# A graph network kernel: the last group of the last layer summed one half of the features behind the other

## The chip, the core and the metric

The kernel runs on one core of a Trainium2 chip. The metric is the device time of one execution in microseconds, as the median of several timed runs. A profile is one further execution, taken with the hardware profiler.

## What is computed

3125 nodes with 256 features each, and 50000 edges from `src` to `dst`, sorted by `dst`. The first layer (L0) sums weighted neighbours, multiplies by a matrix and adds a bias; then a residual and a layer norm. The second part (L1) is the one that matters here: five rounds of the same step with one matrix W, a last residual, a layer norm.

```python
agg = segment_sum(x[src], dst); agg = agg / maximum(deg, 1)[:, None]
h = 0.1 * x0 + 0.9 * agg
out = relu(h @ W)              # five times, x = out of the round before
x = layernorm(x1 + out)        # x1: the result of L0, after its layer norm
```

## The kernel before

The edges are turned into a dense matrix of counts, `adj`, which stays in SBUF in f16. A layer's sum over neighbours is then a dense product of `adj` with the features. Features are split into a high and a low f16 part (`xs[..., 0, :]` and `xs[..., 1, :]`), as are `hT` and the matrix W (`w1s`), and the products of the parts are added in PSUM.

The last stage of the program runs five layers of seven groups. A group is 448 columns, that is 448 destination nodes. For each group TensorE goes over the 25 blocks of 128 source nodes; in each block it issues two half-feature sums (k = 0 and 1, 128 features each) of two parts: 100 matmuls of 128x448 at L1038, into one PSUM bank for each k (banks 0 to 3, in turn between two groups). The last matmul of each k, in block 24, raises `agg_done`.

VectorE then takes, for each k, the sum times the factors of the mean (L859, `mean`) and adds `x0T` (L861). ScalarE copies that to f16 (L611, `hT` high part), VectorE subtracts to get the low part (L867), and `mean_lo` is raised. Within the sums of the next group, at block 8, TensorE runs `make_blocks` for the group before: for each finished block of 128 nodes six matmuls of 128x256 at L1012 (two k by three products of parts), into banks 5, 6 and 7 in turn.

In the last layer VectorE adds the relu of each block to `h` (L881), waits until all of a group's blocks are added, and runs `layernorm`: statistics of each block (L785), their combination (L788), the square root on ScalarE (L583), some small steps, the normalisation (L801). SP stores the group's rows (L385) and the last part of a block (L387). For the last group no next group follows: `make_blocks` waits for `mean_lo` of both halves after the loop.

Each engine runs its own instructions in the order in which the code is written; between engines there are only semaphores. There is no scheduler.

Of the kernel before, what the change touches and what calls it, by code (L numbers as in the profile page):

```python
# [4 lines left out]
def gnn_resnorm_kernel(  # L5
# [48 lines left out]
    G = 5  # L54
# [241 lines left out]
    def group_blocks(g):  # L296

        done, known = min(NB, (g + 1) * GW // P) if g < NG - 1 else NB, g * GW // P
        return [(b, b * P - g // 2 * 2 * GW) for b in range(known, done)]

    def hT_free(layer, g):

# [7 lines left out]
    with nc.Block() as block:  # L310
# [197 lines left out]
        def _(act):  # L508
# [93 lines left out]
            for layer in range(LAYERS):  # L602
                for g in range(NG):
                    n = layer * NG + g
                    at_ = g % 2 * GW
                    if n >= 2:

                        act.wait_ge(out_done, hT_free(layer, g))
                    for k in range(KC):
                        act.wait_ge(meant, 2 * n + k + 1)  # L610
                        nc.scalar.activation(hT[:, k, 0, at_:at_ + GW], x0T[:, k, :], ACT.Copy).then_inc(mean_hi, 1)  # L611
                    if layer < LAYERS - 1:
                        for b, _ in group_blocks(g):
                            act.wait_ge(out_done, layer * NB + b + 1)
                            nc.scalar.activation(xs[:, (layer + 1) % 2, b, 0, :], ps[:, ZL + b % NZL, 0:D],  # L615
                                                 ACT.Relu).then_inc(x_hi, 1)
                    else:
                        deviation(NB // G + g + 1, len(group_blocks(g)))

        @block.vector  # L620
        def _(dve):
# [159 lines left out]
            def layernorm(blocks, n):  # L781

                w = len(blocks)
                for j, b in enumerate(blocks):
                    last = nc.vector.bn_stats(stat[:, j, :], h[:, b, :])  # L785
                link(last)
                for j, b in enumerate(blocks):
                    last = nc.vector.bn_aggr(mean_var[:, b, :], stat[:, j, :])  # L788
                link(last)
                nc.vector.tensor_scalar(ln[:, 0, 0:w], mean_var[:, blocks[0]:blocks[0] + w, 1], EPS, None,  # L790
# [39 lines left out]
            dve.wait_ge(l0_added, count(l0_added, NB * NPAIR))  # L830
            nc.vector.memset(ones16_layers[:], 1.0).then_inc(ones_made, 1)
            for n in range(NB // G):
                layernorm(range(n * G, (n + 1) * G), n + 1).then_inc(x1_ready, 1)
                if n > 0:
                    x1_lo(n - 1)
                else:
                    dve.wait_ge(w1_copied, 1)
                    nc.vector.tensor_tensor(out=w1s[:, :, 1, :], in0=w1, in1=w1s[:, :, 0, :],
                                            op=ALU.subtract).then_inc(w1_split, 1)
            x1_lo(NB // G - 1)  # L840

            for layer in range(LAYERS):
                for g in range(NG):
# [8 lines left out]
                    else:  # L852
                        dve.wait_ge(inv_loaded, 16 * (n - NG + 1))
                    dve.wait_ge(x0T_loaded, 16 * (n + 1))
                    for k in range(KC):
                        dve.wait_ge(agg_done, 2 * n + k + 1)
                        if k > 0:
                            dve.wait_ge(meant, 2 * n + k)
                        link(nc.vector.tensor_tensor(out=mean[:], in0=ps[:, AGG + n % 2 * 2 + k, 0:GW], in1=inv[:],  # L859
                                                     op=ALU.mult))  # L860
                        nc.vector.tensor_tensor(out=x0T[:, k, :], in0=x0T[:, k, :], in1=mean[:],  # L861
                                                op=ALU.add).then_inc(meant, 1)
                    if n >= 2:
                        dve.wait_ge(out_done, hT_free(layer, g))
                    for k in range(KC):
                        dve.wait_ge(mean_hi, 2 * n + k + 1)
                        nc.vector.tensor_tensor(out=hT[:, k, 1, at_:at_ + GW], in0=x0T[:, k, :],  # L867
                                                in1=hT[:, k, 0, at_:at_ + GW], op=ALU.subtract).then_inc(mean_lo, 1)
                    blocks = [b for b, _ in group_blocks(g)]
                    if layer < LAYERS - 1:  # L870
                        for b in blocks:
                            dve.wait_ge(x_hi, (layer + 1) * NB + b + 1)
                            nc.vector.scalar_tensor_tensor(  # L873
                                out=xs[:, (layer + 1) % 2, b, 1, :], in0=ps[:, ZL + b % NZL, 0:D], scalar=0.0,
                                in1=xs[:, (layer + 1) % 2, b, 0, :], op0=ALU.max, op1=ALU.subtract).then_inc(x_lo, 1)
                    else:
                        if g == 0:
                            dve.wait_ge(x1_loaded, 16)
                        for b in blocks:
                            dve.wait_ge(out_done, layer * NB + b + 1)  # L880
                            nc.vector.scalar_tensor_tensor(  # L881
                                out=h[:, b, :], in0=ps[:, ZL + b % NZL, 0:D], scalar=0.0, in1=h[:, b, :],
                                op0=ALU.max, op1=ALU.add).then_inc(out_added, 1)
                        dve.wait_ge(out_added, blocks[-1] + 1)
                        layernorm(blocks, NB // G + g + 1).then_inc(normed, 1)

        @block.tensor
        def _(pe):
# [106 lines left out]
            def sum_degrees(g):  # L995
# [4 lines left out]
                    last = nc.tensor.matmul(ps[:, DEGB, 0:GW], ones16_layers[:], part, start=(n == 0), stop=(n == 2))  # L1000
                last.then_inc(deg_summed, 1)

            def make_blocks(layer, g):
                for b, at_ in group_blocks(g):
                    if layer < LAYERS - 1 or b < NZL:
                        pe.wait_ge(x_lo, (layer + 1) * NB + max(b + 1 - NZL, 0))
                    else:
                        pe.wait_ge(out_added, b + 1 - NZL)
                    n = 0
                    for k in range(KC):  # L1010
                        for a, c in ((0, 0), (0, 1), (1, 0)):
                            last = nc.tensor.matmul(ps[:, ZL + b % NZL, 0:D], hT[:, k, a, at_:at_ + P], w1s[:, k, c, :],  # L1012
                                                    start=(n == 0), stop=(n == 3 * KC - 1))
                            n += 1
                    last.then_inc(out_done, 1)

            for layer in range(LAYERS):
                for g in range(NG):
                    n = layer * NG + g
                    if n >= 2:  # L1020
                        pe.wait_ge(meant, 2 * (n - 1))
                    for b in range(NB):
                        if layer == 0 and b == (4 if g == 1 else 20) and g > 0:
                            sum_degrees(0 if g == 1 else g)
# [11 lines left out]
                        for k in range(KC):  # L1036
                            for c in range(2):
                                last = nc.tensor.matmul(ps[:, AGG + n % 2 * 2 + k, 0:GW], xs[:, layer % 2, b, c, k * P:(k + 1) * P],  # L1038
                                                        adj[:, g * GH:(g + 1) * GH, b, :],
                                                        start=(b == 0 and c == 0), stop=(b == NB - 1 and c == 1),  # L1040
                                                        skip_group_check=True)
                            if b == NB - 1:
                                last.then_inc(agg_done, 1)
                        if n == 0:
                            if b >= 2:
                                pe.wait_ge(x0_copied, b - 1)
# [1 line left out]
                                last = nc.tensor.transpose(ps[:, X0B[b % 2], k * P:(k + 1) * P],  # L1048
                                                           h[:, b, k * P:(k + 1) * P], identf[:])
                            last.then_inc(x0_turned, 1)  # L1050
            pe.wait_ge(mean_lo, 2 * NG * LAYERS)
            make_blocks(LAYERS - 1, NG - 1)


# [20 lines left out]
```

## Time and profile before

| what | value |
|---|---|
| median of 3 timed runs | 1568.14 us (1567.46 to 1568.4) |
| profiled execution, its own time | 1569.72 us |
| its span | 1568.0 us |
| TensorE busy, matmuls | 1419.0 us, 91% |
| VectorE busy | 964.4 us, 62% |
| ScalarE busy | 590.9 us, 38% |
| mean granted clock of TensorE | 0.975 |

The span runs from the first to the last instruction; the rest of the own time lies around it. Busy shares are averages over stages with different limits: the stages before the five layers share the load between engines, and in the layers TensorE is busy nearly all the time. In the views below, times are in us from the start of the span, PE is TensorE, PEld its weight loads, DVE VectorE, ACT ScalarE, and a name such as L1038 is a line of the kernel.

### The profile page before, as it was taken

To read this page: it belongs to the slowest core of one execution; us is meant where nothing else is said; L and a number is where in the kernel's file an instruction comes from. 1 tells how busy PE (TensorE), PEld (TensorE's weight loads), DVE (VectorE), ACT (ScalarE), POOL (GpSimd) and SP (SyncE) were. 2 spreads that over 40 slices of the span, in tenths; PEclk is the share of its full clock that TensorE was granted. 3 is DMA by queue.
4 is the path that set the end of the run, shared out by engine and by line. 5 is a ranking of instruction groups with operands and counts; after the bars stand their busy time and mean duration, and the time that the engine had idled before them with its cause. 6 is when DMAs were issued, how large, how long until landed. Compare 5 with 4: busy or idle time off the path is not lost.

```text
span 1568.0 us, 31862 instructions
## 1 busy us (share of the span) xinstructions
PE 1419.0 (91%) x8398; PEld 798.7 (51%) x8399; DVE 964.4 (62%) x2947; ACT 590.9 (38%) x1667; POOL 170.0 (11%) x703
## 2 busy tenths in 40 slices
PE   3777899999999989898479999999999999999996
PEld 2422455555555555455244555555555555555553
DVE  6566799999999999998847765222222212223444
ACT  1567777777767667674231110111110101110000
POOL 2422222222221111110000000000000000000000
PEclk9999999999999999999589999999999999999998
DMA  3000233323334344445340000111110011131013
GB/s 107 1 0 16 76 64 59 60 59 65 70 69 78 70 75 80 76 85 92 121 126 25 25 25 18 36 36 36 36 36 26 29 36 36 36 117 38 18 36 100
DMA packets 195483, 85.88 MB, mean 55 GB/s; under 512 B 168175, under 2 KB 194019, under 8 KB 194950
## 3 DMA queue, kind: packets, MB, share of 16 engines
q1 hardware_dynamic: 195334, 84.25, 22.7%
q8 instruction: 50, 0.82, 0.2%
q14 instruction: 99, 0.81, 0.2%
HBM read 31.85 MB, written 11.40 MB: 28 GB/s over the span
## 4 chain that ended last, share of the span: by engine, by line
PE 70%; DVE 11%; issue 8%; ACT 6%; DMA 2%; ACTq 1%; DVEq 1%; POOLq 0%; POOL 0%; SPq 0%
PE ps L1038 42%; PE ps L945 6%; PE ps L1012 5%; PE ps L948 5%; PE ps L942 5%; PE ps L965 5%; DVE h L751 3%; ACT lo_rows L531 2%; ACT wadj L544 2%; ACT adj L547 1%; DVE lo_rows L736 1%; DMA wadjT<-wadj 1%; DVE key_rows L738 1%; PE ps L477 1%; DVE lo_rows L742 1%
## 5 line engine op out<-in xcount | busy, mean ns | idle before, releaser
L1038 PE MATMUL ps<-adj,xs 128*128 128x448 f16 x3500 | 679.0, 354 | 12.7 <-DVE xs L808 12.7
L1038 PEld LDWEIGHTS ps<-adj,xs 128*128 128x128 f16 x3500 | 344.0, 98 | 325.9 <-issue 17.9
L965 PE MATMUL ps<-y,wadjT 128*128 (+2 forms) x1875 | 245.3, 279 | 13.6 <-DMA wadjT<-wadj 3.9
L942 PE MATMUL ps<-key_rows,lo_rows 128*128 128x400 f16 x658 | 221.1, 336 | 29.0 <-DVE key_rows L738 19.2
L531 ACT ACTIVATE lo_rows<-lo_rows,scal 128x128 f16<-128x128 f16 x658 | 231.4, 398 | 29.9 <-DVE lo_rows L736 29.6
L945 PE MATMUL ps<-key_rows,lo_rows 128*128 128x400 f16 x658 | 222.0, 337 | 22.8 <-ACT lo_rows L531 12.4
L859 DVE TENSOR_TENSOR mean<-ps,inv 128x448 f32<-128x448 f32 x70 | 43.7, 625 | 310.9 <-PE ps L1038 306.7
L611 ACT ACTIVATE hT<-x0T 128x448 f16<-128x448 f32 x70 | 40.4, 577 | 488.6 <-DVE x0T L861 488.6
L948 PE MATMUL ps<-key_rows,lo_rows 128*128 128x400 f16 x658 | 220.4, 335 | 1.1 <-DVE lo_rows L742 0.2
L965 PEld LDWEIGHTS ps<-y,wadjT 128*128 128x128 f16 (+1 forms) x1875 | 178.2, 100 | 83.2 <-issue 25.3
L751 DVE TENSOR_TENSOR h<-ps,h 128x512 f32<-128x512 f32 (+1 forms) x325 | 204.5, 659 | 12.1 <-PE ps L965 12.1
L738 DVE TENSOR_SCALAR key_rows<-iota_key,scal 128x400 f16<-128x400 f16 x658 | 208.2, 316 | 0.2 <-issue 0.2
L442 POOL TENSOR_TENSOR scal<-tab,win_key 128x4 f32 (+1 forms) x658 | 146.1, 225 | 513.7 <-ACT lo_rows L531 329.6
L736 DVE TENSOR_SCALAR lo_rows<-iota_lo,scal 128x128 f16<-128x128 f16 x658 | 162.9, 248 | 55.6 <-PE ps L948 26.9
L544 ACT ACTIVATE wadj<-ps 128x400 f16<-128x400 f32 x196 | 98.8, 504 | 161.4 <-PE ps L948 150.9
L534 ACT ACTIVATE lo_rows<-lo_rows,scal 128x128 f16<-128x128 f16 x329 | 129.4, 393 | 0.0
L724 DVE TENSOR_TENSOR wadj<-ps,wadj 128x400 f16<-128x400 f32 x196 | 111.3, 568 | 12.4 <-ACT wadj L544 11.2
L942 PEld LDWEIGHTS ps<-key_rows,lo_rows 128*128 128x128 f16 x658 | 64.2, 98 | 106.7 <-issue 50.4
L945 PEld LDWEIGHTS ps<-key_rows,lo_rows 128*128 128x128 f16 x658 | 64.2, 98 | 101.3 <-ACT lo_rows L531 71.5
L873 DVE SCALAR_TENSOR_TENSOR xs<-ps,xs 128x256 f16<-128x256 f32 x100 | 42.5, 425 | 110.4 <-ACT xs L615 110.4
L547 ACT ACTIVATE adj<-ps 128x400 f32 (+1 forms) x196 | 97.5, 498 | 0.0
L1012 PE MATMUL ps<-w1s,hT 128*128 128x256 f16 x750 | 89.1, 275 | 3.9 <-DVE hT L867 3.8
(119 smaller groups left out, 691.4 us busy)
## 6 DMA issues: line engine op xcount, KB each, us to landing
x0T<-x0T_scratch SPq DMA_DIRECT2D x35, 448.0 KB, 3.8
inv<-inv_scratch SPq DMA_DIRECT2D x28, 224.0 KB, 3.8
wadjT<-wadj SPq DMA_TRANSPOSE x200, 2.7
x_scratch<-h SPq DMA_DIRECT2D x5, 640.0 KB, 2.9
x0T_scratch<-x0T_ring SPq DMA_DIRECT2D x25, 128.0 KB, 2.1
h<-x_scratch SPq DMA_DIRECT2D x1, 3200.0 KB, 11.4
h<-in_x SPq DMA_DIRECT2D x1, 3072.0 KB
adj_scratch<-adj SPq DMA_DIRECT2D x1, 1600.0 KB, 5.7
```

The costliest lines, as they stand in the source:

```text
L442: nc.gpsimd.tensor_tensor(out=scal[:, s, q, :], in0=tab[:, chunk + q, :], in1=win_key[:, w, :], op=ALU.subtract).then_inc(scal_ready[s][q], 1)
L531: nc.scalar.activation(rows[:, q, 1, :], rows[:, q, 0, :], ACT.Copy, scale=scal[:, s, q, 2:3]).then_inc(wh_made[s][q], 1)
L544: nc.scalar.activation(wadj[slot][:, :, 0, bass.ds(column, WIN)], ps[:, WGT + side, 0:NB * WIN].rearrange("p (b j) -> p b j", j=WIN), ACT. ...
L736: nc.vector.tensor_scalar(rows[:, q, 0, :], iota_lo[:], scal[:, s, q, 1:2], None, ALU.is_equal).then_inc(lo_made[s][q], 1)
L738: nc.vector.tensor_scalar(key_rows[s][:, q], iota_key[:], scal[:, s, q, 0:1], None, ALU.is_equal).then_inc(key_made[s][q], 1)
L751: nc.vector.tensor_tensor(out=h[:, 2 * q:2 * q + n, :], in0=ps[:, L0B + q % 4, 0:n * D].rearrange("p (b c) -> p b c", c=D), in1=h[:, 2 * q ...
L942: nc.tensor.matmul(ps[:, CNT + side, 0:NB * WIN], lo_rows[s][:, q, 0, :], keys, start=first, stop=True, skip_group_check=True)
L945: nc.tensor.matmul(ps[:, WGT + side, 0:NB * WIN], lo_rows[s][:, q, 1, :], keys, start=first, stop=True, skip_group_check=True)
L948: nc.tensor.matmul(ps[:, WGT + side, 0:NB * WIN], lo_rows[s][:, q, 2, :], keys, start=False, stop=True, skip_group_check=True).then_inc(ro ...
L965: last = nc.tensor.matmul(to, wadjT[p % SLOTS][0:rows, b - PIECES[p][0], a, :], y[0:rows, d * 2 + c, :], start=(n == 0), stop=(n == 2))
L1012: last = nc.tensor.matmul(ps[:, ZL + b % NZL, 0:D], hT[:, k, a, at_:at_ + P], w1s[:, k, c, :], start=(n == 0), stop=(n == 3 * KC - 1))
L1038: last = nc.tensor.matmul(ps[:, AGG + n % 2 * 2 + k, 0:GW], xs[:, layer % 2, b, c, k * P:(k + 1) * P], adj[:, g * GH:(g + 1) * GH, b, :], ...
```

## The change

The sums of the last group (n = 34) are no longer issued block by block with both halves: TensorE goes over all 25 blocks for k = 0, then over all 25 for k = 1. The products of the group before stay behind 32 sums (block 8 of both halves before, block 16 of k = 0 now). The last products are issued by halves: three for each of the four blocks with k = 0, then three for each with k = 1, each half behind its own `mean_lo`. VectorE makes the low part of a half (`low_half`) right behind that half's L861 in this group, and behind both in all others. In the last group the statistics of a block stand behind its addition, not behind all additions. Two edits reach all groups without changing what is computed: the wait for `out_done` that protects `hT` stands ahead of the means, and block 24 uses PSUM bank 4 in place of 5.

VectorE at the end of its program, from the means of the last group on; before (`mean`, `x0T` and `hT` are made once for each half, `h` is the output row block, `stat` its statistics):

```order
L859 TENSOR_TENSOR mean<-ps,inv 128x448 [waits agg_done,x0T_loaded,inv_loaded]
L861 TENSOR_TENSOR x0T<-x0T,mean 128x448 [waits dve_chain]
L859 TENSOR_TENSOR mean<-ps,inv 128x448 [waits meant,agg_done]
L861 TENSOR_TENSOR x0T<-x0T,mean 128x448 [waits dve_chain]
L867 TENSOR_TENSOR hT<-x0T,hT 128x448 [waits mean_hi,out_done]
L867 TENSOR_TENSOR hT<-x0T,hT 128x448 [waits mean_hi]
L881 SCALAR_TENSOR_TENSOR h<-ps,h 128x256 [waits out_done] x4
L785 BN_STATS stat<-h 128x6 [waits out_added]
L785 BN_STATS stat<-h 128x6 x3
L788 BN_AGGR mean_var<-stat 128x2 [waits dve_chain]
```

And the same place now:

```order
L871 TENSOR_TENSOR mean<-ps,inv 128x448 [waits out_done,agg_done,x0T_loaded,inv_loaded]
L873 TENSOR_TENSOR x0T<-x0T,mean 128x448 [waits dve_chain]
L862 TENSOR_TENSOR hT<-x0T,hT 128x448 [waits mean_hi]
L871 TENSOR_TENSOR mean<-ps,inv 128x448 [waits meant,agg_done]
L873 TENSOR_TENSOR x0T<-x0T,mean 128x448 [waits dve_chain]
L862 TENSOR_TENSOR hT<-x0T,hT 128x448 [waits mean_hi]
L892 SCALAR_TENSOR_TENSOR h<-ps,h 128x256 [waits out_done]
L897 BN_STATS stat<-h 128x6 [waits out_added]
...
L789 BN_AGGR mean_var<-stat 128x2 [waits dve_chain]
```

The low part of half 0 has moved ahead of the mean of half 1, and addition and statistics alternate, four times each, where four additions stood ahead of four statistics.

TensorE at the end of its program, behind the last products of the group before; before:

```order
L1038 MATMUL ps<-adj,xs 128x448 x68
L1012 MATMUL ps<-w1s,hT 128x256 [waits out_added,mean_lo]
L1012 MATMUL ps<-w1s,hT 128x256 x5
L1012 MATMUL ps<-w1s,hT 128x256 [waits out_added]
L1012 MATMUL ps<-w1s,hT 128x256 x5
...
L310 UNCONDITIONAL_BRANCH
```

And now:

```order
L1041 MATMUL ps<-adj,xs 128x448 x68
L1023 MATMUL ps<-w1s,hT 128x256 [waits out_added,mean_lo]
L1023 MATMUL ps<-w1s,hT 128x256 x2
L1023 MATMUL ps<-w1s,hT 128x256 [waits out_added]
L1023 MATMUL ps<-w1s,hT 128x256 x2
L1023 MATMUL ps<-w1s,hT 128x256 [waits out_added]
L1023 MATMUL ps<-w1s,hT 128x256 x5
L1023 MATMUL ps<-w1s,hT 128x256 [waits mean_lo]
L1023 MATMUL ps<-w1s,hT 128x256 x11
```

The counts of matmuls are the same, 100 sums and 24 products; the wait for the second half stands in the middle of the products, behind twelve of them.

The diff, cut where it only renames the bank or moves a line:

```diff
+    def z_bank(b):
+
+        return ZL + b % NZL if b < NB - 1 else DEGB
...
                 for j, b in enumerate(blocks):
-                    last = nc.vector.bn_stats(stat[:, j, :], h[:, b, :])
-                link(last)
...
+
+                    def low_half(k):
+                        dve.wait_ge(mean_hi, 2 * n + k + 1)
+                        nc.vector.tensor_tensor(out=hT[:, k, 1, at_:at_ + GW], in0=x0T[:, k, :],
+                                                in1=hT[:, k, 0, at_:at_ + GW], op=ALU.subtract).then_inc(mean_lo, 1)
+
+                    if n >= 2:
+                        dve.wait_ge(out_done, hT_free(layer, g))
                     for k in range(KC):
                         dve.wait_ge(agg_done, 2 * n + k + 1)
                         if k > 0:
@@ -860,18 +872,17 @@
                                                      op=ALU.mult))
                         nc.vector.tensor_tensor(out=x0T[:, k, :], in0=x0T[:, k, :], in1=mean[:],
                                                 op=ALU.add).then_inc(meant, 1)
-                    if n >= 2:
-                        dve.wait_ge(out_done, hT_free(layer, g))
-                    for k in range(KC):
-                        dve.wait_ge(mean_hi, 2 * n + k + 1)
-                        nc.vector.tensor_tensor(out=hT[:, k, 1, at_:at_ + GW], in0=x0T[:, k, :],
-                                                in1=hT[:, k, 0, at_:at_ + GW], op=ALU.subtract).then_inc(mean_lo, 1)
+                        if n == LAYERS * NG - 1:
+                            low_half(k)
+                    if n < LAYERS * NG - 1:
+                        for k in range(KC):
+                            low_half(k)
...
+                            if g == NG - 1:
+                                dve.wait_ge(out_added, b + 1)
+                                last = nc.vector.bn_stats(stat[:, b - blocks[0], :], h[:, b, :])
+                        if g < NG - 1:
+                            dve.wait_ge(out_added, blocks[-1] + 1)
+                            for j, b in enumerate(blocks):
+                                last = nc.vector.bn_stats(stat[:, j, :], h[:, b, :])
+                        link(last)
                         layernorm(blocks, NB // G + g + 1).then_inc(normed, 1)
...
+            def make_half(b, at_, k):
+                for n, (a, c) in enumerate(((0, 0), (0, 1), (1, 0))):
+                    last = nc.tensor.matmul(ps[:, z_bank(b), 0:D], hT[:, k, a, at_:at_ + P], w1s[:, k, c, :],
+                                            start=(k == 0 and n == 0), stop=(k == KC - 1 and n == 2), skip_group_check=True)
+                return last
+
...
+            def aggregate(layer, g, b, ks):
+                n = layer * NG + g
+                for k in ks:
+                    for c in range(2):
+                        last = nc.tensor.matmul(ps[:, AGG + n % 2 * 2 + k, 0:GW], xs[:, layer % 2, b, c, k * P:(k + 1) * P],
+                                                adj[:, g * GH:(g + 1) * GH, b, :],
+                                                start=(b == 0 and c == 0), stop=(b == NB - 1 and c == 1),
+                                                skip_group_check=True)
+                    if b == NB - 1:
+                        last.then_inc(agg_done, 1)
 
...
                     if n >= 2:
                         pe.wait_ge(meant, 2 * (n - 1))
+                    if n == LAYERS * NG - 1:
+                        break
...
-            pe.wait_ge(mean_lo, 2 * NG * LAYERS)
-            make_blocks(LAYERS - 1, NG - 1)
+
+
+
+            layer, g = LAYERS - 1, NG - 1
+            for k in range(KC):
+                for b in range(NB):
+                    if k == 0 and b == 16:
+                        pe.wait_ge(mean_lo, 2 * (layer * NG + g))
+                        make_blocks(layer, g - 1)
+                    aggregate(layer, g, b, (k,))
+            last_blocks = group_blocks(g)
+            assert len(last_blocks) <= NZL + 1
+            for k in range(KC):
+                pe.wait_ge(mean_lo, 2 * (layer * NG + g) + k + 1)
+                for b, at_ in last_blocks:
+                    if k == 0 and b < NB - 1:
+                        pe.wait_ge(out_added, b + 1 - NZL)
+                    last = make_half(b, at_, k)
+                    if k == KC - 1:
+                        last.then_inc(out_done, 1)
 
 
 # ---- launch ----
```

## Rows read from the trace of the kernel before

**Rows 1.** The page: its span, and each engine's busy us, share of the span, instructions

```profile
span 1568.0 us, 31862 instructions
...
PE 1419.0 (91%) x8398; PEld 798.7 (51%) x8399; DVE 964.4 (62%) x2947; ACT 590.9 (38%) x1667; POOL 170.0 (11%) x703
```

**Rows 2.** The chain of waits, last 30 us: start us, us, engine, tile, line

```profile
1535.88 12.50 PE ps L1038 x66
...
1548.50 0.64 DVE mean L859
...
1549.89 0.64 DVE mean L859
...
1551.20 0.58 ACT hT L611
...
1551.81 0.64 DVE hT L867
...
1552.49 4.32 PE ps L1012 x24
...
1556.84 0.44 DVE h L881
...
1557.30 1.42 DVE stat L785 x4
...
1558.74 0.39 DVE mean_var L788 x4
...
1561.35 0.65 DVE h L801 x2
```

**Rows 3.** Windows: stretch, its us, busy us of each engine, PEclk, DMA share, GB/s

```profile
1548.80:1552.20 3.40, 0.00 (x0) 0.00 (x0) 3.12 (x6) 1.15 (x2) 0.00 (x0) 1.00 0.00 0
1552.25:1555.60 3.35, 3.10 (x15) 2.24 (x16) 0.94 (x3) 0.00 (x0) 0.00 (x0) 0.50 0.00 0
1555.70:1557.00 1.30, 1.10 (x10) 0.74 (x8) 0.58 (x2) 0.00 (x0) 0.00 (x0) 1.00 0.00 0
```

**Rows 4.** Timeline: start us, us, engine, line, operation, tiles, count; the group before the last

```profile
1514.18 19.08 PE L1038 MATMUL ps<-adj,xs 128*128 128x448 f16 x100
...
1531.49 0.60 SPq L376 DMA_DIRECT2D inv<-inv_scratch  x1
...
1533.10 2.78 PE L1012 MATMUL ps<-w1s,hT 128*128 128x256 f16 x24
1533.95 0.42 DVE L881 SCALAR_TENSOR_TENSOR h<-ps,h 128x256 f32<-128x256 f32 x1 [3.05 <-PE ps L1012]
...
1539.68 1.38 DVE L801 TENSOR_SCALAR h<-h,mean_var,rstd 128x256 f32<-128x256 f32 x4
```

**Rows 5.** One line's instructions: duration ns min/median/max, first and last start, forms

```profile
L1038 PE MATMUL ps<-adj,xs x102: 352/352/353, 1526.7 to 1548.4; 128*128 128x448 f16 x102
...
L1012 PEld LDWEIGHTS ps<-w1s,hT x24: 97/98/98, 1532.9 to 1535.5; 128*128 128x128 f16 x24
L1012 PE MATMUL ps<-w1s,hT x24: 272/273/273, 1533.1 to 1535.6; 128*128 128x256 f16 x24
```

**Rows 6.** DMA issues from 1530 to 1548: KB each, us to landing

```profile
inv<-inv_scratch SPq DMA_DIRECT2D x1, 224.0 KB, 4.0
```

**Rows 7.** Timeline of PE at two idle times, in brackets, earlier in the run

```profile
551.05 0.34 PE L942 MATMUL ps<-key_rows,lo_rows 128*128 128x400 f16 x1 [2.15 <-DVE key_rows L738]
...
638.41 0.34 PE L942 MATMUL ps<-key_rows,lo_rows 128*128 128x400 f16 x1 [2.06 <-DVE key_rows L738]
```

**Rows 8.** Windows behind these two idle times

```profile
551.00:553.00 2.00, 1.93 (x8) 0.78 (x9) 2.00 (x10) 1.84 (x6) 0.61 (x2) 0.78 0.75 32
638.40:640.40 2.00, 1.59 (x8) 0.72 (x9) 2.00 (x8) 1.39 (x6) 0.49 (x3) 1.00 0.20 34
```

**Rows 9.** Timeline: the first of the last four additions

```profile
1553.99 0.42 DVE L881 SCALAR_TENSOR_TENSOR h<-ps,h 128x256 f32<-128x256 f32 x1 [1.55 <-PE ps L1012]
```

**Rows 10.** Groups of instructions from 1526.85 on: busy us, mean ns of one

```profile
L785 DVE BATCH_NORM_STATS2 stat<-h 128x6 f32<-128x256 f32 x8 | 2.8, 415 | 0.1
```

More of the change, by code:

```diff
@@ L614, in _ @@
                             act.wait_ge(out_done, layer * NB + b + 1)
-                            nc.scalar.activation(xs[:, (layer + 1) % 2, b, 0, :], ps[:, ZL + b % NZL, 0:D],
+                            nc.scalar.activation(xs[:, (layer + 1) % 2, b, 0, :], ps[:, z_bank(b), 0:D],
                                                  ACT.Relu).then_inc(x_hi, 1)
@@ L784, in layernorm @@
                 for j, b in enumerate(blocks):
-                    last = nc.vector.bn_stats(stat[:, j, :], h[:, b, :])
-                link(last)
-                for j, b in enumerate(blocks):
                     last = nc.vector.bn_aggr(mean_var[:, b, :], stat[:, j, :])
@@ L832, in _ @@
             for n in range(NB // G):
+                for j in range(G):
+                    last = nc.vector.bn_stats(stat[:, j, :], h[:, n * G + j, :])
+                link(last)
                 layernorm(range(n * G, (n + 1) * G), n + 1).then_inc(x1_ready, 1)
@@ L873, in _ @@
                             nc.vector.scalar_tensor_tensor(
-                                out=xs[:, (layer + 1) % 2, b, 1, :], in0=ps[:, ZL + b % NZL, 0:D], scalar=0.0,
+                                out=xs[:, (layer + 1) % 2, b, 1, :], in0=ps[:, z_bank(b), 0:D], scalar=0.0,
                                 in1=xs[:, (layer + 1) % 2, b, 0, :], op0=ALU.max, op1=ALU.subtract).then_inc(x_lo, 1)
@@ L881, in _ @@
                             nc.vector.scalar_tensor_tensor(
-                                out=h[:, b, :], in0=ps[:, ZL + b % NZL, 0:D], scalar=0.0, in1=h[:, b, :],
+                                out=h[:, b, :], in0=ps[:, z_bank(b), 0:D], scalar=0.0, in1=h[:, b, :],
                                 op0=ALU.max, op1=ALU.add).then_inc(out_added, 1)
-                        dve.wait_ge(out_added, blocks[-1] + 1)
+                            if g == NG - 1:
[5 more added lines that the diff above has]
+                                last = nc.vector.bn_stats(stat[:, j, :], h[:, b, :])
+                        link(last)
                         layernorm(blocks, NB // G + g + 1).then_inc(normed, 1)
@@ L1008, in make_blocks @@
                         pe.wait_ge(out_added, b + 1 - NZL)
-                    n = 0
                     for k in range(KC):
[L1011 to L1014, printed above, removed]
+                        last = make_half(b, at_, k)
                     last.then_inc(out_done, 1)
+            def aggregate(layer, g, b, ks):
[8 more added lines that the diff above has]
+                        last.then_inc(agg_done, 1)
             for layer in range(LAYERS):
@@ L1035, in _ @@
                             pe.wait_ge(x_lo, layer * NB + (b + 1 if b > group_blocks(NG - 2)[-1][0] else 1))
[L1036 to L1043, printed above, removed]
+                        aggregate(layer, g, b, range(KC))
                         if n == 0:
@@ L1050, in _ @@
                             last.then_inc(x0_turned, 1)
-            pe.wait_ge(mean_lo, 2 * NG * LAYERS)
-            make_blocks(LAYERS - 1, NG - 1)
+            layer, g = LAYERS - 1, NG - 1
[12 more added lines that the diff above has]
+                        pe.wait_ge(out_added, b + 1 - NZL)
+                    last = make_half(b, at_, k)
+                    if k == KC - 1:
+                        last.then_inc(out_done, 1)
 _INS = ["x", "src", "dst", "edge_weight", "L0_gnn_W", "L0_gnn_b", "L1_gnn_W"]
```

## The prediction

> **What bounds the kernel now.** I read the busy table first: TensorE is busy for 91% of the span [rows 1], so over the whole run the kernel is a stream of matmuls. The change touches only the last group of the last layer, so the view that decides is the chain of waits over the last 30 us [rows 2]. The reader is to see there that TensorE's stream ends at 1548.38 (L1038, x66), that a serial piece of VectorE and ScalarE follows, then 4.32 us of products with W (L1012, x24), then the statistics and the normalisation on VectorE, to 1562.00, and then the store of the output, to the end of the span at 1568.0 [rows 1]. From 1548.4 on nothing overlaps anything: 10.3 us of the 19.6 us lie between the end of the sums and the start of L788, and that is where the edit works.
>
> Third, the windows with the granted clock [rows 3]: while TensorE idled from 1548.80 to 1552.20 the granted clock still stood at 1.00, but the products from 1552.25 to 1555.60 ran at 0.50, the 1.2 GHz level, and the rest from 1555.70 at 1.00. So the wait of 3.75 us ahead of L1012 also halves the speed of what comes after it.
>
> **The change part by part.** All sums are against the profiled execution: span 1568.0 us, own time 1569.72. The median of the timed runs, 1568.14, lies 1.58 below that, and I move the saving over unchanged.
>
> *Half 0 goes under the sums of half 1.* TensorE issues the same 100 sums and 24 products of the group before; only the order differs. Sums start every (19.08 - 0.352)/99 = 0.189 us [rows 4, 5]. The group before has its products after 32 sums, in both orders, and they end at 1535.7; 18 more sums finish half 0 at about 1535.72 + 18 x 0.189 + 0.35 = 1539.5. VectorE is then still in the layer norm of the group before, which ends at 1539.68 + 1.38 = 1541.06 [rows 4]. From there half 0 takes the steps of [rows 2] once: 0.64 (L859) + 0.64 (L861, as long as L867) + 0.58 (L611 on ScalarE) + 0.64 (L867) and some 0.03 between each two, 2.6 us, so its part of hT stands at about 1543.7, and the sums of half 1 end at 1548.4. The cover is 4.7 us. The later of the two transfers that half 0 needs was issued at 1531.49 and took 4.0 us [rows 4, 6], so it is there long before. Were this cover gone, half 0 would stand where it stands now, which is the third rival below.
>
> On the path after 1548.4 only the chain of half 1 is left. The two L859 rows start at 1548.50 and 1549.89, so half 0 takes 1.39 us out, and the wait of the last products ends at 1552.49 - 1.39 = 1551.10.
>
> *Products by halves.* The twelve of half 0 (four blocks by three) run right behind the sums: 12 x (2.78 - 0.273)/23 = 12 x 0.109 = 1.31 us [rows 4, 5], from about 1548.6 to 1549.9. They are hidden by VectorE's chain, and even at twice the duration they would end near 1551.2. TensorE then idles about 1.2 us instead of 3.75. Does the clock fall in that? Idles of 2.06 us (to 638.41) were followed by a granted clock of 1.00; one of 2.15 us (to 551.05) by a fall in the stretch behind it, which averages 0.78 [rows 7, 8]. An idle of 1.2 us is shorter than both; I take full speed for the twelve of half 1, and half speed as the other bound.
>
> When does the first addition start? At full speed the first addition of the group before starts 0.85 us after the first of its six products (1533.10 to 1533.95); three products fewer is 0.33 less, and a weight load of 0.10 (L1012 PEld, 98 ns) that is no longer ahead of time is added: 0.62 [rows 4, 5]. At half speed it started 1.50 after the wait's end (1552.49 to 1553.99); less 3 x 0.21, twice the row's spacing, that is 0.86 [rows 2, 9]. First addition: 1551.72 (bounds 1551.62, without the weight load, and 1551.96).
>
> *Statistics behind each addition.* At full speed a block is now done every 0.33 us, at half speed every 0.64; VectorE needs more than either, so it sets the pace, and TensorE's clock no longer matters after the first block. An addition followed by statistics that wait for it: 1556.84 to 1557.30, 0.46 from start to start. Statistics followed by an instruction that waits for nothing of VectorE: four take 1.42 with 0.415 for one, so (1.42 - 0.415)/3 = 0.33 from start to start [rows 2, 10]. The next addition reads PSUM, and no row shows such an addition behind statistics; bounds are 0.33 and, as if it waited too, 0.46; I take 0.35, near the row of the same engine without a wait. The last statistics end 0.42 after their start and L788 follows 0.02 later. So L788 starts at 1551.72 + 4 x 0.46 + 3 x 0.35 + 0.44 = 1555.05. It started at 1558.74: **3.69 us less**. Bounds: 1551.62 + 1.84 + 0.99 + 0.44 = 1554.89 (3.85 less) and 1551.96 + 1.84 + 1.38 + 0.44 = 1555.62 (3.12 less).
>
> On the price of those four waits the rows show 0.46 with a wait and 0.33 without, so 0.13 each. The Trainium skill (VectorE: DVE Perf Modes, The DRAIN you can't avoid) says that VectorE's next instruction waits for the pipeline to empty in any case, and that a semaphore after each instruction costs nothing more than one after the last. By that rule the four handovers would be 4 x 0.13 = 0.5 us cheaper, and the time 1563.9. The rows disagree with it here, so I give that result a chance of 0.03 inside the forecast's own.
>
> *What I cost at nothing.* The wait for out_done that now stands ahead of each group's L859 is met well before: the blocks that it asks for are multiplied within the current group's sums (1533.10, with the sums ending at 1548.4). Queued behind it are only the instructions that wait for the sums anyway. The statistics moved out of layernorm stand in the same place for all other groups. The last block's new bank (4 in place of 5) is not waited for: bank 5 would hold block 21 until its addition, which now needs half 1. SP's queue has the same rows in the same order; the last stores, which take the 6.0 us from 1562.00 to the end of the span [rows 1, 2], move forward as a whole.
>
> Sum: 1568.0 - 3.7 = 1564.3 us of span, 1566.0 for a profiled execution, **1564.5 us** as a median of timed runs, 0.23% less.
>
> **The rivals.** What a measurement of this kernel can tell from no change is about 0.2%, 3.1 us, so 1565.0 is the line. The forecast lies 0.5 us past it, and the timed runs spread over 0.9 us.
>
> 1. *The gain is a little smaller.* The clock falls in the 1.2 us of idle, and each addition waits behind the statistics for the full 0.46: 3.1 us less, 1565.0, on the line. For it: the fall after 2.15 us of idle [rows 8]. Against: the half speed costs at most 0.24 us, as VectorE sets the pace after it.
>
> 2. *Sums in one bank do not overlap: slower.* The sums took two banks by turns, two matmuls each; now 50 in a row add into one. A sum's duration is 0.352 and its spacing 0.189 [rows 4, 5]. If a matmul had to see the one before it written to the same bank, the 100 sums would cost up to 0.163 us more each, 16.3 us, and the time would be 1568.1 - 3.7 + 16.3 = 1580.7. It makes the kernel slower by over 0.2% from (3.1 + 3.7)/100 = 0.068 us per sum. Against it: six products in a row add into one bank, at 0.109 from start to start with a duration of 0.273 [rows 4, 5], so they overlap.
>
> 3. *Half 0 is not hidden.* If VectorE came to it only after the sums of half 1 (it would have to be 4.7 us late, or held by the moved wait), the products of half 1 would start at 1552.49 as before, at half speed: first addition at 1553.35, L788 at 1556.7, 2.0 us less, 1566.1. This is also the case in which the change does not do what it says; the order of the program speaks against it.
>
> **How the numbers follow.** Forecast 0.80, of which 0.05 falls short of the line by the spread of the runs; first rival 0.13; second 0.03; third 0.04. Faster by over 0.2%: 0.75. Within 0.2%: 0.05 + 0.13 + 0.04 = 0.22. Slower: 0.03. The range reaches from the greatest saving with half the spread of the runs (1568.14 - 3.85 - 0.5 = 1563.8, taken as 1563.7) to the third rival, 1566.1; only the second rival and the tails lie outside.
>
> **What would show it.** Right: the last row of the sums still ends at about 1548.4; L862 (the low half) of half 0 lies near 1543; half 1's products start at about 1551.1 with a granted clock of 1.00; four additions, each with its statistics behind it, 0.8 us apart; the first L789 (L788 before) near 1555.05. Wrong: sums spaced wider than 0.19 us (second rival); L862 of half 0 after 1548.4 (third); a granted clock of 0.50 at 1551, or more than 0.85 us from one addition to the next (first). A shift of anything ahead of 1526 would be a cost that I have not seen.

## The result and the profile after

| | before | changed kernel |
|---|---|---|
| median, first session, 10 runs each | 1568.17 us (1567.05 to 1570.34) | 1564.01 us (1561.27 to 1565.36) |
| ratio to before, 95% interval | | 0.9974 (0.9965 to 0.9984) |
| second session: 26 and 10 runs | 1567.73 us | 1564.13 us; 0.9978 (0.9969 to 0.9988) |
| profiled execution: own time, span | 1569.72, 1568.0 us | 1563.84, 1562.1 us |
| mean granted clock | 0.975 | 0.978 |

The kernel is faster by 4.2 and 3.6 us in the two sessions; 3.7 were forecast. The two spans differ by 5.9 us, which is more than either, so the first thing to settle is how much of that lies where the change is.

The page of the changed kernel, its span and engines (busy us, share of the span, instructions), answers to [rows 1]:

```profile
span 1562.1 us, 31862 instructions
...
PE 1415.4 (91%) x8398; PEld 796.9 (51%) x8399; DVE 964.6 (62%) x2947; ACT 590.5 (38%) x1667; POOL 168.3 (11%) x703
```

The timeline (start us, us, engine, line, operation, tiles, count) answers to [rows 4] and shows half 0 under the sums:

```profile
1530.81 2.78 PE L1023 MATMUL ps<-w1s,hT 128*128 128x256 f16 x24
...
1537.40 1.38 DVE L802 TENSOR_SCALAR h<-h,mean_var,rstd 128x256 f32<-128x256 f32 x4
1538.70 0.62 DVE L871 TENSOR_TENSOR mean<-ps,inv 128x448 f32<-128x448 f32 x1
...
1540.68 0.62 DVE L862 TENSOR_TENSOR hT<-x0T,hT 128x448 f16<-128x448 f32 x1 [0.70 <-ACT hT L615]
...
1546.29 1.47 PE L1023 MATMUL ps<-w1s,hT 128*128 128x256 f16 x12
...
1549.10 1.49 PE L1023 MATMUL ps<-w1s,hT 128*128 128x256 f16 x12 [1.34 <-DVE hT L862]
```

The products of the group before start at 1530.81; before, at 1533.10. So 2.3 of the 5.9 us lie ahead of this start, which stands behind 32 of the last group's sums in both kernels, and it moves from run to run: over the ten traces of this case it lies between 1529.59 and 1533.10, and the earliest is that of a kernel (the filler, below) that is the kernel before, unchanged, up to the end of the last sums. Most of the difference is there 1000 us earlier: the 431st matmul of one line (L942 before, L960 now) ends an idle time of TensorE at 460.63 before and at 458.20 now, at 458.13 with the filler, and at 459.59 in a second trace of the changed kernel. What makes it move these traces do not show. From here on I therefore measure the **tail**, from that start to the first combination of statistics (L788 before, L789 now): 1558.74 - 1533.10 = 25.64 before, 1552.92 - 1530.81 = **22.11** now, and 22.11 again in a second trace of the changed kernel. That is 3.53 us.

The chain of waits (start us, us, engine, tile, line) answers to [rows 2]:

```profile
1533.59 12.88 PE ps L1041 x68
...
1546.49 0.64 DVE mean L871
...
1547.81 0.58 ACT hT L615
...
1548.42 0.64 DVE hT L862
...
1549.10 0.52 PE ps L1023 x3
...
1549.64 0.43 DVE h L892
...
1550.10 0.43 DVE stat L897
...
1550.89 0.43 DVE stat L897
...
1552.92 0.39 DVE mean_var L789 x4
```

The reader is to see what is gone: one pair of L859 and L861, the 4.32 us of products as one piece, and the pile of four statistics. In their place stand one chain of half 1 (1546.49 to 1549.06), 0.52 us of products ahead of the first addition, and additions and statistics by turns, 0.79 us for a pair. The windows (stretch, its us, busy us of each engine, granted clock, DMA share, GB/s) answer to [rows 3]:

```profile
1546.10:1547.60 1.50, 1.50 (x14) 1.17 (x12) 1.07 (x2) 0.00 (x0) 0.00 (x0) 1.00 0.00 0
1547.60:1549.10 1.50, 0.17 (x2) 0.00 (x0) 0.80 (x2) 0.58 (x1) 0.00 (x0) 1.00 0.00 0
1549.10:1550.60 1.50, 1.49 (x12) 1.09 (x12) 0.92 (x3) 0.00 (x0) 0.00 (x0) 1.00 0.00 0
```

TensorE idles for nearly all of the middle stretch, 1.34 us by the timeline, and the granted clock stays at 1.00, the 2.4 GHz level, in all three.

### The profile page after: what moved, and what is told of

The parts are those of the page before. It is cut to its first block, busy times and chain, and to the rows that moved or that the text cites. A ratio compares the mean times of both kernels' runs of the same rounds, so it can differ in the third digit from the quotient of the medians.

```text
span 1562.1 us, 31862 instructions
## 1 busy us (share of the span) xinstructions
PE 1415.4 (91%) x8398; PEld 796.9 (51%) x8399; DVE 964.6 (62%) x2947; ACT 590.5 (38%) x1667; POOL 168.3 (11%) x703
## 4 chain that ended last, share of the span: by engine, by line
PE 70%; DVE 12%; issue 8%; ACT 6%; DMA 1%; DVEq 1%; ACTq 1%; POOLq 0%; POOL 0%; SPq 0%
PE ps L1041 42%; PE ps L963 6%; PE ps L983 5%; PE ps L966 5%; PE ps L960 5%; PE ps L1023 5%; DVE h L755 3%; ACT lo_rows L535 2%; ACT wadj L548 2%; DVE lo_rows L740 1%; ACT adj L551 1%; DMA wadjT<-wadj 1%; DVE key_rows L742 1%; PE ps L481 1%; DVE lo_rows L746 1%
## 5 line engine op out<-in xcount | busy, mean ns | idle before, releaser
L960 PE MATMUL ps<-key_rows,lo_rows 128*128 128x400 f16 x658 | 220.2, 335 | 29.3 <-DVE key_rows L742 20.6
L960 PEld LDWEIGHTS ps<-key_rows,lo_rows 128*128 128x128 f16 x658 | 64.2, 97 | 107.1 <-issue 50.8
L963 PEld LDWEIGHTS ps<-key_rows,lo_rows 128*128 128x128 f16 x658 | 64.0, 97 | 101.0 <-ACT lo_rows L535 71.5
L966 PEld LDWEIGHTS ps<-key_rows,lo_rows 128*128 128x128 f16 x658 | 64.1, 97 | 52.2 <-DVE lo_rows L746 11.3
```

The lines of the kernel that those rows point to most:

```text
L960: nc.tensor.matmul(ps[:, CNT + side, 0:NB * WIN], lo_rows[s][:, q, 0, :], keys, start=first, stop=True, skip_group_check=True)
L963: nc.tensor.matmul(ps[:, WGT + side, 0:NB * WIN], lo_rows[s][:, q, 1, :], keys, start=first, stop=True, skip_group_check=True)
L966: nc.tensor.matmul(ps[:, WGT + side, 0:NB * WIN], lo_rows[s][:, q, 2, :], keys, start=False, stop=True, skip_group_check=True).then_inc(ro ...
```

## The experiments

The filler, the sums by halves, the statistics alone and the late half 0 were timed once each (1564.78, 1566.46, 1568.68 and 1566.88 us, beside 1569.36 for the kernel before), so that only their traces are used.

**The clock alone.** Before this run one could hold that the last products were slow for another reason than TensorE's idle time ahead of them. The kernel before gets 32 matmuls into that wait, whose results nobody reads.

```diff
+            for i in range(32):
+                nc.tensor.matmul(ps[:, DEGB, 0:D], xs[:, 0, i % 20, 0, 0:P], w1s[:, 0, 0, :], start=True, stop=True)
             pe.wait_ge(mean_lo, 2 * NG * LAYERS)
```

> The kernel before with 32 matmuls of 128x256 into a PSUM bank that nobody reads, put into TensorE's wait ahead of the last products (added work, no part of the computation). Measure: the tail, from the first product of the group before to the first combination of statistics, 25.64 us before. Theory: the idle time of 3.75 us is what makes the last products run at a granted clock of 0.50; with the filler they run at 1.00, the first addition comes 0.95 behind the wait and the last 1.97 later, so the tail is 19.4 + 2.9 + 0.46 + 1.44 = 24.2. Rival (the clock falls for the stretch whatever TensorE does in it, or the filler itself delays the products): 25.6 or more.

The timeline and the window over the last products:

```profile
1529.59 2.78 PE L1012 MATMUL ps<-w1s,hT 128*128 128x256 f16 x24
...
1545.07 3.66 PE L1052 MATMUL ps<-w1s,xs 128*128 128x256 f16 x32
...
1548.99 2.79 PE L1012 MATMUL ps<-w1s,hT 128*128 128x256 f16 x24 [0.26 <-DVE hT L867]
...
1553.72 0.38 DVE L788 BATCH_NORM_AGGREGATE mean_var<-stat 128x2 f32<-128x6 f32 x4
```

```profile
1549.00:1551.70 2.70, 2.70 (x24) 2.26 (x24) 1.27 (x3) 0.00 (x0) 0.00 (x0) 1.00 0.00 0
```

The tail is 1553.72 - 1529.59 = 24.13, where 24.2 was expected. The filler (L1052) fills the wait, the 24 products take 2.79 us in place of 4.31, and the granted clock over them is 1.00. The theory holds: 1.51 us of the tail were the price of the idle time ahead of the products.

**Sums by halves, nothing else.** This keeps the order of the sums and the early half 0, but takes the products of a block in one piece and the statistics behind all additions.

```diff
-                            if g == NG - 1:
-                                dve.wait_ge(out_added, b + 1)
-                                last = nc.vector.bn_stats(stat[:, b - blocks[0], :], h[:, b, :])
...
-                pe.wait_ge(mean_lo, 2 * (layer * NG + g) + k + 1)
...
+            pe.wait_ge(mean_lo, 2 * (layer * NG + g) + KC)
...
```

> One part of the change alone: the sums by halves with half 0 made early, but the products whole (six for each block, behind both halves) and the statistics behind all additions. Measure: the tail, from the first product of the group before to the first combination of statistics; 25.64 us in the kernel before, 22.11 in the changed one. Theory (half 0's chain and the clock each count by themselves): products start at 18.3 instead of 19.4. TensorE idles some 2.6 us ahead of them; if its clock stays, the last addition starts 0.95 + 3 x 0.655 = 2.9 later and the tail is 18.3 + 2.9 + 0.46 + 1.44 = 23.1; if it falls as in the kernel before, 24.5. Rival (half 0's cover is the whole gain, the halves of the products and the statistics bring nothing): 22.1.

```profile
1532.46 2.78 PE L1019 MATMUL ps<-w1s,hT 128*128 128x256 f16 x24
...
1550.76 2.79 PE L1019 MATMUL ps<-w1s,hT 128*128 128x256 f16 x24 [2.65 <-DVE hT L862]
1551.62 0.42 DVE L892 SCALAR_TENSOR_TENSOR h<-ps,h 128x256 f32<-128x256 f32 x1 [0.93 <-PE ps L1019]
...
1555.49 0.38 DVE L789 BATCH_NORM_AGGREGATE mean_var<-stat 128x2 f32<-128x6 f32 x4
```

```profile
1548.10:1550.70 2.60, 0.01 (x1) 0.00 (x0) 1.87 (x3) 0.58 (x1) 0.00 (x0) 1.00 0.00 0
1550.80:1553.50 2.70, 2.70 (x24) 2.22 (x24) 1.27 (x3) 0.00 (x0) 0.00 (x0) 1.00 0.00 0
```

Its tail is 1555.49 - 1532.46 = 23.03: the first branch of the expectation, with the clock at 1.00 through 2.65 us of idle time and behind it. That it held over 2.65 us was seen in this one trace, and shorter idle times went both ways (last section). The rival, that half 0's cover is the whole gain, falls; the next run shows what the halves of the products add.

**Products by halves, statistics grouped.** The changed kernel with only the statistics put back.

```diff
-                            if g == NG - 1:
-                                dve.wait_ge(out_added, b + 1)
-                                last = nc.vector.bn_stats(stat[:, b - blocks[0], :], h[:, b, :])
-                        if g < NG - 1:
-                            dve.wait_ge(out_added, blocks[-1] + 1)
-                            for j, b in enumerate(blocks):
-                                last = nc.vector.bn_stats(stat[:, j, :], h[:, b, :])
+                        dve.wait_ge(out_added, blocks[-1] + 1)
+                        for j, b in enumerate(blocks):
+                            last = nc.vector.bn_stats(stat[:, j, :], h[:, b, :])
```

> The changed kernel with one part undone: the statistics stand behind all four additions again. Measure: the tail, from the first product of the group before to the first combination of statistics, 22.11 us in the changed kernel. With products by halves TensorE delivers a block every 0.33 us. Theory (what the trace of the changed kernel suggests): the alternation gains nothing there, since each addition is waited for, 0.45 to the statistics and 0.34 behind them; without it the additions start 0.34 apart and only one is waited for: 18.83 + 3 x 0.34 + 0.46 + 1.44 = 21.75, 0.35 us less. Rival (the prediction's reading, the statistics hide behind the products): 22.5 or more. In the time neither can be told from the spread of the runs; the trace decides.

```profile
1530.57 2.78 PE L1019 MATMUL ps<-w1s,hT 128*128 128x256 f16 x24
...
1548.86 1.48 PE L1019 MATMUL ps<-w1s,hT 128*128 128x256 f16 x12 [1.33 <-DVE hT L862]
1549.40 1.42 DVE L892 SCALAR_TENSOR_TENSOR h<-ps,h 128x256 f32<-128x256 f32 x4 [0.60 <-PE ps L1019]
1550.85 1.40 DVE L897 BATCH_NORM_STATS2 stat<-h 128x6 f32<-128x256 f32 x4
1552.29 0.38 DVE L789 BATCH_NORM_AGGREGATE mean_var<-stat 128x2 f32<-128x6 f32 x4
```

The tail is 1552.29 - 1530.57 = 21.72, expected 21.75: **0.39 us less than with the statistics behind each addition**. Four additions take 1.42 and four statistics 1.40, with one wait between the two. In time the version cannot be told from the changed kernel: 1563.91 us, ratio to before 0.9974 (0.9964 to 0.9984).

**Statistics behind each addition, nothing else.** The same edit on the kernel before.

```diff
                                 op0=ALU.max, op1=ALU.add).then_inc(out_added, 1)
+                            if g == NG - 1:
+                                dve.wait_ge(out_added, b + 1)
+                                last = nc.vector.bn_stats(stat[:, b - blocks[0], :], h[:, b, :])
...
```

> The kernel before with one part of the change: in the last group the statistics of a block stand behind its addition. Measure: the tail, from the first product of the group before to the first combination of statistics, 25.64 us before. Theory: TensorE sets the pace of the additions there (1.28, 0.91, 0.66 us apart), three of four statistics fit in the gaps, and one stays behind the last addition: 25.64 - 3 x 0.33 = 24.65. Rival (the alternation delays the additions as much as it hides): 25.3 to 25.6.

```profile
1533.01 2.78 PE L1019 MATMUL ps<-w1s,hT 128*128 128x256 f16 x24
...
1555.19 0.42 DVE L881 SCALAR_TENSOR_TENSOR h<-ps,h 128x256 f32<-128x256 f32 x1 [0.39 <-PE ps L1019]
...
1556.01 0.42 DVE L881 SCALAR_TENSOR_TENSOR h<-ps,h 128x256 f32<-128x256 f32 x1
...
1557.71 0.38 DVE L785 BATCH_NORM_AGGREGATE mean_var<-stat 128x2 f32<-128x6 f32 x4
```

The tail is 1557.71 - 1533.01 = 24.70, expected 24.65. So the same edit brings 0.94 us where TensorE delivers a block every 0.66 us or more, and costs 0.39 where it delivers one every 0.33 us (three products of 0.11).

**Half 0 taken out from under the sums.** The prediction's third rival, built:

```diff
+                    if n == LAYERS * NG - 1:
+                        dve.wait_ge(agg_done, 2 * n + 2)
                     for k in range(KC):
                         dve.wait_ge(agg_done, 2 * n + k + 1)
```

> The changed kernel with one part undone: VectorE waits for the sums of both halves before it begins with half 0. Measure: the tail, from the first product of the group before to the first combination of statistics; 25.64 us before, 22.11 in the changed kernel. Theory: the cover of half 0 is worth its whole chain of 2.6 us (0.64 + 0.64 + 0.58 + 0.64 and the gaps), less some 0.1, since the low part of half 0 now stands ahead of half 1's mean: 24.6 at full clock, up to 24.9 if the clock falls. The prediction's own third rival put it at 2.0 us less than before, 23.6, with the old order of the two halves.

```profile
1530.63 2.78 PE L1025 MATMUL ps<-w1s,hT 128*128 128x256 f16 x24
...
1549.04 0.62 DVE L873 TENSOR_TENSOR mean<-ps,inv 128x448 f32<-128x448 f32 x1
1549.18 4.40 PE L1025 MATMUL ps<-w1s,hT 128*128 128x256 f16 x24 [2.91 <-DVE hT L862]
...
1552.60 0.42 DVE L894 SCALAR_TENSOR_TENSOR h<-ps,h 128x256 f32<-128x256 f32 x1 [1.02 <-PE ps L1025]
...
1555.88 0.38 DVE L789 BATCH_NORM_AGGREGATE mean_var<-stat 128x2 f32<-128x6 f32 x4
```

Its chain of waits, where VectorE takes over from the sums, and the window over the first of its last products:

```profile
1533.41 12.88 PE ps L1043 x68
...
1546.51 0.64 DVE mean L873
```

```profile
1549.20:1551.50 2.30, 2.30 (x11) 1.62 (x12) 1.62 (x3) 0.58 (x1) 0.00 (x0) 0.50 0.00 0
```

The tail is 1555.88 - 1530.63 = 25.25, 3.14 more than in the changed kernel and 0.35 above the upper end that I expected. Half 0's chain ahead of half 1's is 2.53 of it (1546.51 to 1549.04), as expected. Another 0.20 is the start of that chain, which I had not counted: it comes 0.22 behind the last sum here (1546.29 to 1546.51) and 0.02 in the changed kernel (1546.47 to 1546.49); the trace shows VectorE's queue passing two waits (L868 and L870) one behind the other in between. The rest is TensorE's: after 2.91 us of idle time the products of half 0 run at a granted clock of 0.50 and are still running when half 1 is ready, so VectorE idles for 1.02 us ahead of its first addition, 0.60 in the changed kernel; I had counted the lower clock for the last three products only. That the cover is worth at least its chain holds. The price of 2.0 us less than before that the prediction gave its third rival does not: in this order it would have been 25.64 - 25.25 = 0.4. The prediction left the means of the two halves 1.39 us apart, as before; with the low part of half 0 ahead of half 1's mean they are 2.53 apart.

**The two edits that reach all groups.** The kernel before with the moved wait and with bank 4 for block 24.

```diff
+                    if n >= 2:
+                        dve.wait_ge(out_done, hT_free(layer, g))
                     for k in range(KC):
                         dve.wait_ge(agg_done, 2 * n + k + 1)
...
-                            nc.scalar.activation(xs[:, (layer + 1) % 2, b, 0, :], ps[:, ZL + b % NZL, 0:D],
+                            nc.scalar.activation(xs[:, (layer + 1) % 2, b, 0, :], ps[:, z_bank(b), 0:D],
...
```

> The kernel before with only the two edits that reach all groups: the wait for out_done ahead of the means, and block 24 in bank 4. Theory: neither is on a path; the time is that of the kernel before within the spread of runs (ratio 0.998 to 1.002), and the tail (first product of the group before to the first combination of statistics) stays 25.6 us. Rival: the part of the measured gain that lies ahead of the last two groups comes from these edits; then the time is some 0.5 to 2 us less than before and the first product of the group before starts some 2 us earlier than 1533.1 in the trace.

1568.68 us over 11 runs, ratio 1.0002 (0.9993 to 1.0011); its tail is 1558.57 - 1532.94 = 25.63 and the products of the group before start within 0.2 us of the kernel before. No cost and no gain shows, to within 0.1%.

**The changed kernel again.**

> The changed kernel once more, on the same chip as the three beside it. Theory: its tail is 22.1 us again, and whatever else its time differs by from the kernel before lies ahead of the last two groups and moves from run to run: in the first trace the first product of the group before started 2.3 us earlier than in the trace of before. Rival: that start is again 2 us earlier than before's 1533.1, so it belongs to the change.

1564.13 us, ratio 0.9978 (0.9969 to 0.9988); tail 1554.53 - 1532.42 = 22.11. The products of the group before start 1.6 us later than in the first trace of the same kernel, so that start is not a mark of the change.

**One step further.** If the waits between an addition and its own statistics are the cost, statistics one block behind should keep the overlap without them; and the products with the high part of half 1 can run while its low part is made.

```diff
-                            if g == NG - 1:
-                                dve.wait_ge(out_added, b + 1)
-                                last = nc.vector.bn_stats(stat[:, b - blocks[0], :], h[:, b, :])
+                            if g == NG - 1 and b > blocks[0]:
+                                dve.wait_ge(out_added, b)
+                                last = nc.vector.bn_stats(stat[:, b - 1 - blocks[0], :], h[:, b - 1, :])
...
+            pe.wait_ge(mean_hi, 2 * (layer * NG + g) + 2)
+            for b, at_ in last_blocks:
+                for c in range(2):
+                    nc.tensor.matmul(ps[:, z_bank(b), 0:D], hT[:, 1, 0, at_:at_ + P], w1s[:, 1, c, :],
+                                     start=False, stop=False, skip_group_check=True)
...
```

> The changed kernel, carried on: each block's statistics stand behind the next block's addition, so that no instruction waits for the one directly ahead of it, and the products with the high part of half 1 run while VectorE makes its low part, so that one matmul for each block is left behind the last wait. Measure: the tail, from the first product of the group before to the first combination of statistics, 22.11 us in the changed kernel. Theory: first addition 0.35 to 0.4 behind the last wait instead of 0.54, then eight instructions 0.34 apart: 18.3 + 0.37 + 7 x 0.34 + 0.45 = 21.5, 0.6 us less than the changed kernel, some 1563.4 us. Rival (additions and statistics by turns cost more than 0.34 from start to start even without a wait): 21.9 or more.

The start of the tail, and the chain of waits:

```profile
1530.44 2.78 PE L1026 MATMUL ps<-w1s,hT 128*128 128x256 f16 x24
```

```profile
1548.08 1.05 PE ps L1100 x8
1549.12 0.12 PE ps L1104
...
1549.27 0.76 DVE h L892 x2
1550.03 0.33 DVE stat L897
1550.36 0.32 DVE h L892
...
1552.03 0.39 DVE mean_var L789 x4
```

The tail is 1552.03 - 1530.44 = 21.59, 0.52 less than the changed kernel. Additions and statistics by turns now stand 0.33 apart, so the first half of the idea holds. The second brought nothing: the first addition is 1549.27 - 1530.44 = 18.83 behind the start of the tail, exactly as in the changed kernel (1549.64 - 1530.81). Eight products were put into the time of the low part, and they take longer (1.05 us) than the low part does (0.64), so the last four start behind them and not behind the wait. The median is 1563.22 us, ratio 0.9971 (0.9960 to 0.9982). Its tail is the shortest of these kernels (22.11 in the changed kernel, 21.72 with the statistics grouped), but in time it cannot be told from the changed kernel.

## Why the prediction came out

The four pieces of the tail, each from two traces: the clock 25.64 - 24.13 = 1.51, half 0 under the sums 24.13 - 23.03 = 1.10 (without the filler, since the clock held there by itself), products by halves 23.03 - 21.72 = 1.31, statistics by turns 21.72 - 22.11 = -0.39. Together 3.53 us; forecast 3.69. The pieces belong to this order of building: taken alone, on the kernel before, statistics by turns bring 0.94. The border between the second and the third rests on the full clock behind 2.65 us of idle time, which was seen once.

- *Half 0 under the sums.* Right: VectorE took it at once behind the layer norm of the group before, and its low part ended at 1540.68 + 0.62 = 1541.3, 5 us ahead of the sums' end. The sums kept their pace in one bank, the second rival:

```profile
L1041 PE MATMUL ps<-adj,xs x69: 352/352/353, 1530.6 to 1546.1; 128*128 128x448 f16 x69
```

  69 sums from 1530.6 to 1546.1, with 24 products of 0.109 between: (15.5 - 2.6)/68 = 0.19, as before.
- *The end of the wait for half 1.* This step missed, by 0.29 us. It was forecast 1551.10 - 1533.10 = 18.00 behind the start of the tail and came at 1549.10 - 1530.81 = 18.29. The prediction took 1548.38 for the end of TensorE's stream and let half 1's chain begin at 1548.50, the old time. But that was the end of half 0's last sum; the last of all starts at 1548.4 and lasts 0.352 [rows 5], two sums or 0.38 us later, and the new chain can only begin behind it. Of the 0.38, 0.28 shows, as the mean started 0.12 us behind its sum before (1548.38 to 1548.50) and 0.02 now (1546.47 to 1546.49).
- *The granted clock.* Right: 1.34 us of idle time where 1.2 was forecast, and 1.00 behind it.
- *The first addition.* 0.54 behind the wait, forecast 0.62: of the 0.10 for a weight load that I had added, 0.02 shows.
- *Statistics behind each addition.* The spacing came as forecast: a pair takes 0.79 (1550.10 to 1550.89), 0.46 of it from an addition to its statistics (1549.64 to 1550.10), which leaves 0.33 to the next addition, where I took 0.35; and 3.28 us from the first addition to L789 in place of 3.33. By luck these 0.05 and the 0.08 of the first addition offset part of the 0.29, so that the sum missed by 0.16 only. What the sum did not ask is what the four additions and four statistics in a row would take in the same place. The run says 0.39 less. So this part of the change is a loss inside a gain, and the prediction, which only priced the new order, did not see it.
- *The rule of the Trainium skill* that a semaphore after each instruction costs nothing more (VectorE: DVE Perf Modes, The DRAIN you can't avoid), measured there on eight copies, does not hold for these instructions: 0.46 with the wait for the instruction directly ahead, 0.33 with one for the instruction before that, and 0.39 us over the group. The prediction's "in any case" was too strong a reading, too: the same section of the Trainium skill adds that a next instruction that is not held back starts earlier. The trace agrees with that: additions and statistics of 0.42 us follow each other by 0.33. The measurement decides. The time of 1563.9 that the prediction worked out by the rule lies nearer to both medians (1564.01 and 1564.13) than its own 1564.5; it takes the trace to tell that the handovers were not cheaper.
- *Nothing elsewhere.* Right for the two edits that reach all groups (1.0002). The timed runs spread over 4.1 us in the first session, though, not over the 0.9 that the three runs before had shown, so the margin of 0.5 us to the line of 0.2% was thinner than it read. Both intervals lie below 1.0000, so the gain is shown; both reach above 0.998 (0.9984 and 0.9988), so a gain of more than 0.2% is not.

## What to carry to other kernels

This is what one kernel bears out. At the end of a program nothing follows to hide a chain, so split the last reduction along the axis that the next step can take in pieces, and let the pieces' chains run under the rest of the reduction; a wait that shrinks can also keep TensorE's clock up, which here was worth more than the piece of chain itself (1.51 against 1.10 us). Put a follow-up instruction behind its producer only where the producer waits for data; where data come faster than the engine takes them, keep one instruction between the two (0.33 in place of 0.46 us from start to start). And when two runs of a kernel start the changed part at different times, measure from a mark just ahead of the change.

## What the runs showed of the hardware

The fall of TensorE's clock does not follow from the length of the idle time alone. Behind 2.91 and 3.75 us of idle time the granted clock was 0.50 at once; behind the 1.34 us of the changed kernel it was 1.00, and so it was behind 1.33 us in two further traces. In between both happen. In the run with the sums by halves 2.65 us were followed by 1.00. And the two idle times of [rows 7] came out the other way round in other traces, at the same matmuls. Behind 2.15 us the clock fell in the kernel before, to 0.50 from 552.50 on; in the trace with the filler it stayed at 1.00:

```profile
548.45 0.34 PE L942 MATMUL ps<-key_rows,lo_rows 128*128 128x400 f16 x1 [2.15 <-DVE key_rows L738]
```

```profile
548.50:552.50 4.00, 3.78 (x23) 2.03 (x24) 4.00 (x17) 3.07 (x10) 0.61 (x2) 1.00 0.08 16
```

Behind 2.06 us it held in the kernel before; in the trace with half 0 late it fell to 0.50 within 2.6 us:

```profile
635.97 0.34 PE L962 MATMUL ps<-key_rows,lo_rows 128*128 128x400 f16 x1 [2.06 <-DVE key_rows L742]
```

```profile
638.50:639.50 1.00, 1.00 (x7) 0.70 (x5) 1.00 (x3) 0.78 (x3) 0.20 (x1) 0.50 0.00 0
```

What decides between the two outcomes stays open. So the full clock behind an idle time of 2 to 2.7 us is not to be counted on because one trace shows it; the 1.34 us of the changed kernel are shorter than each of these.
